# One TensorE semaphore a micro-step, and ScalarE's value slots weighed in other quarters of a tile

### What does this kernel compute?

```python
q = (feat @ Wq).reshape(N, H, D)            # N, F, H, D = 3125, 256, 4, 64
k = (feat_c @ Wk).reshape(N, H, D)
v = (feat_c @ Wv).reshape(N, H, D)
e = einsum('ehd,ehd->eh', k[src], q[dst]) / sqrt(H * D)
ex = exp(e - segment_max(e, dst)[dst])
a = ex / segment_sum(ex, dst)[dst]
ft2 = segment_sum(v[src] * a[..., None], dst)
...
kv_mod = einsum('bhni,bhnj,bhne->bhije', kn, kn, vN)      # mixing, H = 8, D = 32
kv = einsum('bhnd,bhne->bhde', kn, vN)
y = A * einsum('bhni,bhnj,bhije->bhne', qn, qn, kv_mod) + scale ** 2 * Bc * einsum('bhnd,bhde->bhne', qn, kv) + scale ** 4 * Cc * vsum
...
xn = layernorm(x)
x = x + gnn(xn, src, dst) + mix(xn)
x = x + ffn(layernorm(x))                  # 8 experts, the best two of each row
```

### What does the change do?

TensorE's functions return their last product instead of raising semaphores of their own, and the last product of a micro-step raises one semaphore, `stepped`. The consumers wait for the count that a finished micro-step has reached. Only the products ahead of the loop keep semaphores of their own. Apart from that, ScalarE weighs slot 0 of a tile in quarter 3, slots 1 and 2 in quarter 0 of the next tile, and slot 3 in quarter 1, and none in quarter 2.

```diff
+        def after_step(eng, i):
+            wait(eng, stepped, steps_to[i])
+
+        def after_q_of_rows(eng, n, g):
+            if n == 0:
+                eng.wait_ge(q_ready[g], 1)
+            elif n > 0:
+                after_step(eng, micros(n - 1, 1 + g)[-1])
...
             def times_q(n, g):
                 dve.wait_ge(landed[n % RING * 2 + g], 16 * L * (n // RING + 1))
-                dve.wait_ge(q_ready[g], n + 1)
+                after_q_of_rows(dve, n, g)
...
             def add_sums(u, kind):
-                dve.wait_ge(slv_ready, u * 4 + kind + 1)
+                after_step(dve, key_step(u, (0, 2, 4, 5)[kind]))
...
             def settle_rows(n):
-                act.wait_ge(found, n + 1)
+                after_rows_found(act, n)
...
             def exps(n):
                 act.wait_ge(less_ready, n + 1)
-                act.wait_ge(q_ready[0], min(n + 2, TILES))
+                after_q_of_rows(act, min(n + 1, TILES - 1), 0)
...
                     if kind == "k" and u >= 0 and k < HM:
-                        act.wait_ge(kf_ready, u * HM + k + 1)
+                        after_step(act, i - 1)
                         act.activation(phi_k[k % 2], kf_ps[k % 2], ACT.Square).then_inc(kphi_ready, 1)
...
                     if c == 3 and n < TILES:
                         weigh_slot(n, 0)
-                    elif c < 3 and 0 < n <= TILES:
-                        weigh_slot(n - 1, 1 + c)
+                    elif c == 0 and 0 < n <= TILES:
+                        weigh_slot(n - 1, 1)
+                        weigh_slot(n - 1, 2)
+                    elif c == 1 and 0 < n <= TILES:
+                        weigh_slot(n - 1, 3)
...
-                    pe.matmul(kf_ps[k % 2], k_.turned_parts[u % 2][:, k, 0:TP], x.pair3[:, :], start=True, stop=True).then_inc(kf_ready, 1)
+                    return pe.matmul(kf_ps[k % 2], k_.turned_parts[u % 2][:, k, 0:TP], x.pair3[:, :], start=True, stop=True)
...
-            def mix_last(i):
+            def mix_last(i, mm):
                 for kind, u, k in micro_steps_of(i):
                     if kind == "k":
-                        k_last(u, k)
+                        mm = k_last(u, k) or mm
                     elif kind == "q":
-                        q_last(u, k)
+                        mm = q_last(u, k) or mm
                     elif kind == "end" and k == 2:
-                        project(NT - 1)
+                        mm = project(NT - 1)
                 for kind, u, k in micro_steps_of(i + 1):
                     if kind == "k":
-                        k_pairs(u, k)
+                        mm = k_pairs(u, k) or mm
                     elif kind == "q":
-                        q_pairs(u, k)
+                        mm = q_pairs(u, k) or mm
+                if mm is not None:
+                    mm.then_inc(stepped, 1)
...
-                        q_of_rows(n + 1, 0)
+                        mm = q_of_rows(n + 1, 0)
                     if c == 1 and n + AHEAD < TILES:
-                        find_rows(n + AHEAD)
+                        mm = find_rows(n + AHEAD)
...
-                    mix_last(last)
+                    mix_last(last, mm)
```

More of the change, by code:

```diff
@@ L626, in __init__ @@
         (self.order, self.squared, self.logged, self.rooted, self.scaled, self.rounded, self.rest_ready, self.middle, self.split,
-         self.turned, self.ready) = (s.sem(f"{name}_{x}") for x in (
-             "order", "squared", "logged", "rooted", "scaled", "rounded", "rest_ready", "middle", "split", "turned", "ready"))
+         self.ready) = (s.sem(f"{name}_{x}") for x in (
+             "order", "squared", "logged", "rooted", "scaled", "rounded", "rest_ready", "middle", "split", "ready"))
     @staticmethod
@@ L695, in act_turn_out @@
     def act_turn_out(self, act, u):
-        act.wait_ge(self.turned, u + 1)
         act.activation(self.turned_parts[u % 2][:, :, 0:TP], self.turn_ps[:, :, 0:TP], ACT.Copy).then_inc(self.ready, 1)
@@ L721, in micros, with key_step, query_step, has_products @@
     return range(i + i // EXTRA, i + 1 + (i + 1) // EXTRA)
+def key_step(u, k):
+    return 9 * (u + 1) + k
+def query_step(u, k):
+    return Q_MICRO + 9 * (u + 1) + k
+def has_products(i):
+    now, soon = micro_steps_of(i), micro_steps_of(i + 1)
+    return (any(kind == "k" and (u >= 0 or k in (2, 5, 7)) or kind == "coef" and (k == 1 - KEEP or 0 <= k <= HM)
+                or kind == "q" and (k > 0 if u >= 0 else k == 7) or kind == "end" and k == 2 for kind, u, k in now)
+            or any(kind in "kq" and u >= 0 and k < HM for kind, u, k in soon))
+def raises():
+    done, count = {}, 0
+    for n in range(TILES + 1):
+        for c in range(4):
+            for i in micros(n, c):
+                edges = i == micros(n, c)[-1] and c in (1, 2) and n + 1 < TILES
+                count += has_products(i) or edges
+                done[i] = count
+    return done
 def stage_edges_and_mix(nc, a, t):
@@ L805, in stage_edges_and_mix @@
         late_ready, late_read = s.sem("late_ready"), s.sem("late_read")
[L806 to L810, removed]
+        ksq_ready, v1_ready, kphi_ready, g_kept, g_read, slv_read, fixed = (
+            s.sem("k_" + n) for n in ("sq", "v1", "phi", "g_kept", "g_read", "slv_read", "fixed"))
+        m_half, c_order, coef_ready = (s.sem(n) for n in ("m_half", "coef_order", "coef_ready"))
+        qT_ready, qphi_ready, log_ready, inv_ready, y_ready, biased_ready = (
+            s.sem("q_" + n) for n in ("T2", "phi", "log", "inv", "y", "biased"))
         scratch = Unit.scratch(s)
@@ L815, in stage_edges_and_mix, with after_rows_found, after_nodes_found @@
                   x.q_factor[:, :])
+        stepped, steps_to = s.sem("pe_stepped"), raises()
         block = s.block()
+        def after_step(eng, i):
+            wait(eng, stepped, steps_to[i])
+        def after_rows_found(eng, n):
+            if 0 <= n < AHEAD:
+                eng.wait_ge(found, n + 1)
+            elif n >= AHEAD:
+                after_step(eng, micros(n - AHEAD, 1)[-1])
+        def after_nodes_found(eng, n):
+            if 0 <= n < AHEAD:
+                eng.wait_ge(local_found, n + 1)
+            elif n >= AHEAD:
+                after_step(eng, micros(n - AHEAD, 2)[-1])
+        def after_q_of_rows(eng, n, g):
[3 more added lines that the diff above has]
+                after_step(eng, micros(n - 1, 1 + g)[-1])
         @block.gpsimd
@@ L832, in next_blocks @@
             def next_blocks(n):
-                wait(sp, found, n - NBUF + 1)
+                after_rows_found(sp, n - NBUF)
                 load_blocks(sp, t, n, blocks_in[n % NBUF])
@@ L837, in load_q @@
                 for g in range(G):
-                    wait(sp, q_ready[g], n - 1)
+                    after_q_of_rows(sp, n - 2, g)
                 for g in range(G):
@@ L871, in compare @@
                     dve.wait_ge(blocks_in[n % NBUF], G * 32 * (n // NBUF))
-                wait(dve, local_found, n - 1)
+                after_nodes_found(dve, n - 2)
                 dve.scalar_tensor_tensor(later[n % 2][:, :, :], place[:, :, :], float(128 * G * n),
@@ L930, in late @@
             def late(u, kind):
-                dve.wait_ge(late_ready, u * 2 + kind + 1)
+                if u == 0:
+                    dve.wait_ge(late_ready, kind + 1)
+                else:
+                    after_step(dve, key_step(u - 2, (2, 5)[kind]))
                 if kind == 0:
@@ L982, in coef @@
                 if h == -1:
-                    dve.wait_ge(g_turned, 3)
+                    after_step(dve, COEF_MICRO + 1)
                     for half in range(2):
@@ L992, in coef @@
                 elif 0 <= h < HM:
-                    dve.wait_ge(rs_ready, h + 1)
+                    after_step(dve, COEF_MICRO + KEEP + h)
                     coef_order(dve.tensor_tensor(x.g_acc[:, h, :, :], x.g_acc[:, h, :, :], rs_ps[h % 2], ALU.subtract))
@@ L996, in coef @@
                 elif h == HM + 1:
-                    dve.wait_ge(m_ready, HM)
+                    after_step(dve, COEF_MICRO + KEEP + HM)
                     for h in range(HM):
@@ L1027, in add_bias @@
             def add_bias(u):
-                dve.wait_ge(out_ready, u + 1)
+                after_step(dve, query_step(u + 1, 2))
                 wait(dve, added, u)
@@ L1149, in settle_nodes @@
             def settle_nodes(n):
-                act.wait_ge(local_found, n + 1)
+                after_nodes_found(act, n)
                 act.activation(spread[n % NBUF][:, :, :], local_ps, ACT.Abs, bias=t.pcol[:, :]).then_inc(gap_ready, 1)
@@ L1193, in unit_steps @@
                 elif u + 1 < NT and k == 8:
+                    after_step(act, (query_step if unit is q_ else key_step)(u, 7))
                     unit.act_turn_out(act, u + 1)
@@ L1201, in mix_first @@
                     if kind == "k" and u >= 0 and k < HM:
-                        act.wait_ge(kf_ready, u * HM + k + 1)
+                        after_step(act, i - 1)
```

(93 more changed lines are left out.)

### What does the profiler show before the change?

How to read it: one execution, slowest core, us unless ns; L and a number is a source line. 1 busy time by engine, 2 the same in 40 slices (tenths; PEclk the granted TensorE clock), 3 DMA queues, 4 the chain that set the end, 5 groups by cost and what they waited for, 6 DMA issues and landing times. The chain is left out here.

```text
span 2226.4 us, 45726 instructions
## 1 busy us (share of the span) xinstructions
PE 1903.5 (85%) x12641; PEld 1371.9 (62%) x12641; DVE 1748.1 (79%) x3515; ACT 1475.8 (66%) x4918; POOL 1211.2 (54%) x1183
## 2 busy tenths in 40 slices
PE   6878888888888788888888884898999579999997
PEld 3433333333333566666666662777988479999997
DVE  7589889988998988989899987797999854444442
ACT  1357667777777578888898884786555255555554
POOL 0277777766777667777777771684000024444443
PEclk9979889999999788999999995898999789999999
DMA  8688887877878778888888885794010382122121
GB/s 228 192 243 245 251 242 235 248 224 230 247 239 241 225 212 246 243 257 256 245 248 256 258 254 157 239 311 135 18 33 30 109 271 37 31 37 36 32 35 19
DMA packets 227731, 406.06 MB, mean 182 GB/s; under 512 B 58972, under 2 KB 129809, under 8 KB 227521
## 3 DMA queue, kind: packets, MB, share of 16 engines
q0 software_dynamic: 83712, 250.84, 39.5%
q1 hardware_dynamic: 120852, 116.88, 17.2%
q10 hardware_dynamic: 22957, 35.95, 4.4%
HBM read 345.66 MB, written 58.83 MB: 182 GB/s over the span
## 5 line engine op out<-in xcount | busy, mean ns | idle before, releaser
L826 POOL DMA_INDIRECT ring<-kv_tab,idx x904 | 915.8, 1013 | 331.9 <-issue 273.7
L1170 ACT ACTIVATE val<-ring,val 128x64 f32<-128x64 f32 x1808 | 475.7, 340 | 7.3 <-DVE part L928 6.7
L885 DVE TENSOR_TENSOR ring<-ring,tile_bank 128x1024 f32<-128x1024 f32 x226 | 274.2, 1213 | 8.0 <-ACT tile_bank L1160 4.5
L890 DVE TENSOR_REDUCE score<-ring 128x16 f32<-128x1024 f32 x226 | 268.0, 1210 | 0.0
L1286 PE MATMUL tile_bank<-q_win,spread 128*128 128x256 f32 x452 | 164.0, 448 | 109.5 <-DVE val L914 101.4
L2240 POOL DMA_INDIRECT out<-e_yw,to_row x56 | 120.4, 2150 | 221.6 <-DVE e_yw L2267 205.1
L2225 POOL DMA_INDIRECT xr<-rows,from_row x56 | 57.3, 1024 | 289.5 <-issue 289.2
L2316 PE MATMUL e_h<-e_xT,e_now 128*128 128x128 f32 x1792 | 210.9, 276 | 0.7 <-DVE e_now L2257 0.7
L2316 PEld LDWEIGHTS e_h<-e_xT,e_now 128*128 128x128 f32 x1792 | 206.1, 193 | 1.2 <-DVE e_now L2257 1.1
L2331 PE MATMUL e_yps<-e_now,e_hT 128*128 128x256 f32 x896 | 202.5, 379 | 0.0
L2281 ACT ACTIVATE e_now<-e_w_all 128x2048 f32 x56 | 106.9, 1911 | 131.2 <-PE e_yps L2331 128.8
(11 more groups left out here) (424 smaller groups left out, 4684.5 us busy)
## 6 DMA issues: line engine op xcount, KB each, us to landing
g_ring<-parts SPq DMA_DIRECT2D x137, 260.0 KB, 4.2
parts<-part ACTq DMA_DIRECT2D x113, 260.0 KB
q_win<-q_tab SPq DMA_DIRECT2D x226, 128.0 KB
e_w_all<-L_ffn_W SPq DMA_DIRECT2D x16, 1024.0 KB, 11.9
ring<-kv_tab,idx POOLq DMA_INDIRECT x904
kv_tab<-kv_t SPq DMA_DIRECT2D x25, 224.0 KB
blocks<-t SPq DMA_DIRECT2D x216, 5.0 KB
blocks<-t SPq DMA_DIRECT2D x216, 0.0 KB
```

The source lines that it names most:

```text
L826: pool.indirect_dma_start(out=ring[:, n % RING, g * L + e, :], out_offset=None, in_=t.kv_tab, in_offset=bass.IndirectOffsetOnAxis(ap=idx[n ...
L885: dve.tensor_tensor(k, k, bcast(q_ps[g].unsqueeze(1), 128, L, F), ALU.mult).then_inc(q_read[g], 1)
L890: dve.tensor_reduce(score[:, :, g, :], ring[:, n % RING, g * L:(g + 1) * L, 0:F].rearrange("p s (h d) -> p s h d", h=HG), AX.X, ALU.add).t ...
L1170: one = act.activation(val[n % 2][:, 1, e, h, 0:DG], ring[:, n % RING, L + e, F + h * DG:F + (h + 1) * DG], ACT.Copy, scale=val[n % 2][:, ...
```

### How fast was the old version?

| | |
|---|---|
| median of 3 runs | 2229.2 us (2220.74 to 2233.83) |
| the profiled execution | 2228.14 us, span 2226.4 us |
| mean granted TensorE clock | 0.921 |
| TensorE busy | 1903.5 us (85%) |
| VectorE busy | 1748.1 us (79%) |
| ScalarE busy | 1475.8 us (66%) |
| GpSimd busy | 1211.2 us (54%) |

### What did the forecast say?

VectorE and GpSimd were taken as nearly full, delayed by ScalarE's weighed values. About 25 us of the fold's 48.3 us wait would return, the one semaphore costing nothing, giving 2204 us, from 2180 to 2226.

### What happened to the run time?

The edit cost 0.66% of the run time.

The change made the kernel slower by two thirds of a per cent: 2245.5 us (median of 14 runs, 2237.8 to 2251.9) against 2230.1 us before (2220.7 to 2238.7), a ratio of 1.0066 with a 95% interval of 1.0048 to 1.0083. The profiled execution of after took 2231.5 us, less than any of its 14 timed runs, so its rows show which waits there are and understate the loss.

What follows compares the result with a forecast made beforehand.

Steps and rivals of the forecast that it cites:

- What sets the pace: Tile stage: VectorE and GpSimd nearly full; their waits for ScalarE's weighed values, 48.3 us and 50.6 us, are one delay.
- How much of the fold's wait comes back: VectorE ahead of the fold: some 0.7 of 1.35 us returns, about 25 of 48.3 us; exponentials end only at 722.15 us.
- The one semaphore, priced at nothing: One semaphore a micro-step costs nothing: the square already waits for a step's last product, most other consumers come later.
- The warning that was given: Two slots in quarter 0 delay quarter 1's square about 1 us: about 2265 us; slower by over 0.5% had chance 0.08.

### Why was the prediction wrong?

**The main cause.** The kernel became slower because VectorE now waits for whole micro-steps of TensorE where it used to wait for one product in them. With that one semaphore alone and ScalarE's old order the kernel took 2253.9 us, 1.0111 of before (1.0056 to 1.0165). With ScalarE's new slot order alone, and all of TensorE's semaphores kept, it took 2213.5 us, 0.9920 of before (0.9895 to 0.9944). The full change lies at 1.0066: a gain of 0.8% and a cost that, by 1.0066 over 0.9920, is about 1.5%.

**What sets the pace.** The prediction said that VectorE and GpSimd are nearly full in this stage and that the waits for ScalarE's weighed values are real delays. For VectorE this held: with the slot order alone its wait ahead of the fold was gone (48.8 us to 1.2 us), and the kernel was faster. For GpSimd it was not shown: its wait for the same values fell in the same run, from 50.6 us to 16.9 us, and no run takes one away without the other.

**How much of the fold's wait comes back.** It forecast that about 25 of 48.3 us come back, and that the rest, some 23 us, is spent waiting for the exponentials after an early fold. The order alone gave 18 us by its ratio (0.8% of 2228 us; 12 to 23 us by the interval) and 14 us by the medians. So the size was too high. The mechanism is there and is the smaller part: the wait for the exponentials grew by 7.3 us only, from 2.7 us to 10.0 us. What was not counted is that in the query part VectorE also ran into the projection (0.8 us to 12.2 us) and the inverse (13.1 us to 18.2 us), which together give back 16.5 us. That the forecast came as near as it did is in part luck.

**The one semaphore, priced at nothing.** This is the step that failed. The reason given was that ScalarE's square already waits for a product that ends the step, and that most other consumers come later. The first half held. With own semaphores for the sums, the coefficients, the rows and nodes, the late projections and the bias, and the squares still on the step's end, the kernel took 2211.9 us, 0.9937 of before. The second half failed for a few consumers. VectorE's additions of the running sums come one micro-step later in program order, but TensorE is still inside the earlier micro-step then: in one unit the sums were complete at 650.94 us, a projection of 2.44 us and other products followed, and VectorE, idle for 2.25 us, got them at 655.35 us. Over the stage the waits ahead of the sums were 50.4 us, where they had been 1.1 us. Giving the sums alone their semaphore back brought 1.0066 down to 1.0016. The late projections came next: with semaphores of their own for the sums, the coefficients, the rows and the nodes the kernel took 0.9984 of before, and with those of the late projections and the bias added 0.9937, while the bias' own had changed nothing when it was added to the sums' (1.0019 where 1.0016 was). From the other side, the new slot order with all semaphores kept, and only the sums and late additions made to wait for the closing pair product as well, took 1.0028 of before, 1.1% above the slot order alone. So these waits by themselves make up most of the 1.5%. The profiled executions say the same of the key part alone: its coefficients were done at 782.4 us before, 775.1 us with the slot order alone, 794.5 us after the full change, 768.3 us with the five kinds of semaphores back, and 795.7 us with only the late waits added.

**The warning that was given.** The prediction named as the way to a slower kernel that two slots in quarter 0 make ScalarE's squares late. It was not this: the slot order alone is faster. So the slower kernel, which had been given a chance of 0.08, came by the semaphore, which had been priced at nothing.

**What the trace before could have told.** The groups of the sums (L966, L969) and of the late additions (L935, L937) in the kernel before, 110 to 1300 us:

```profile
L966 DVE TENSOR_TENSOR slv_acc<-slv_acc,bank_t 1x264 f32<-1x264 f32 (+1 forms) x50 | 20.6, 412 | 0.1
L935 DVE TENSOR_TENSOR xn_buf<-bank_l,xn_buf 125x512 f32<-125x512 f32 x25 | 17.1, 685 | 20.2 <-PE bank_l L1293 20.2
L969 DVE TENSOR_TENSOR slv_acc<-slv_acc,bank_t 128x132 f32<-128x132 f32 x50 | 14.2, 285 | 1.0 <-PE bank_t L1309 1.0
L937 DVE TENSOR_TENSOR x_buf<-bank_l,xn_buf 125x256 f32<-125x256 f32 x25 | 10.5, 422 | 11.2 <-PE bank_l L1293 10.9
```

The sums had almost no wait (1.1 us for 100 additions), and the late additions behind them had 31.4 us, nearly all for `bank_l`. VectorE was therefore often at this place before TensorE had ended the micro-step. A wait for the end of the step had to be expected there, and the product that ends it comes after the one that the late addition already waits for.

**What stays open.** The semaphores of the coefficients, and those of the rows and nodes, moved the time by less than the intervals each (1.0016 to 0.9996 to 0.9984), so their shares are not known. Nor is the part of TensorE's clock. Its mean granted clock, as the median of the timed runs, was 0.922 before, 0.919 with the slot order alone, 0.913 after and 0.919 with the five kinds of semaphores back. Runs of one and the same kernel differ with it too: the kernel before took 2238.6 us in a run at 0.915 and 2221.0 us in one at 0.927, and the profiled execution of the full change ran at 0.920 and took 2231.5 us. So much of the 15 us lost comes together with the lower clock, and whether the waits lower the clock, or something else does, was not separated. Two steps are free of this. Putting back the semaphore of the sums gained half a per cent with the clock as low as before it (0.912 against 0.913), and the late waits in the key part cost 1.1% with the clock of the slot order alone (0.918 against 0.919).

### What carries over to other kernels?

Before several semaphores of a producer are merged into one at the end of a group, look for each consumer at how long after its own product the group ends, and whether the consumer's engine is already there by then: a consumer whose row has no wait, followed by one that waits for a later product of the same group, is the one that will pay. Merge only those that already wait for the last product. And when a wait of the fullest engine is taken away, count the next waits it will run into: here 18 us (12 to 23 us) of 48 us came back.

### What did the runs show of the hardware?

Raising fewer semaphores gave nothing that can be seen. The kernel in which the sums, the coefficients, the rows and nodes, the late projections and the bias have their own semaphores back no longer raises those of the pair products, their sums, the turned parts and the queries, some 900 raises, and raises 471 for the steps instead; it took 0.9937 of before (0.9919 to 0.9956), where the new slot order with all of them took 0.9920 (0.9895 to 0.9944). The Trainium skill, "TensorE: Matmul & The Clock Gate", section "The cost: per-tile semaphore tail", puts one increment behind packed tiles at some 26 ns, because increments serialise. By that figure some 430 raises fewer would be an estimated 11 us if each stood on the path. No gain of this size shows in these two ratios, and the waits for ends of micro-steps that this kernel still has could hide a part of one. TensorE has room beside: with the slot order alone it waited 82.3 us for VectorE ahead of the queries.

Less waiting of GpSimd did not bring the full change a gain either. In the profile after the change its wait for ScalarE's values was down from 50.6 us to 19.8 us, and the idle time put down to issue was up from 262.7 us to 297.8 us, with the gathers no further ahead (858 against 867 in the same stretch). What GpSimd waits for in the time put down to issue, the profile does not show.
